# Value products of a head group as one step, two small operations moved from VectorE to GpSimd, and a new order

## The chip, the cores and the metric

The kernel runs on the 8 cores of one Trainium2 chip, all with the same program. Each core owns one tile of 128 tokens of the output; the time is that of the slowest core, in microseconds (us) on the device. Three runs of the kernel before took 142.16, 142.23 and 143.59 us; the median is 142.23 us.

## The reference, cut to what matters

```python
x = L0_attn_hidden_states                                   # 1 x 1024 x 256
x = x + 0.5 * ffn(layernorm(x))                             # mixture of 8 experts, the 2 best of each token
x = x + attention(layernorm(x))                             # 16 heads of 16 columns, softmax over 1024 keys
x = x + 0.5 * ffn(layernorm(x))                             # the same network and weights again

def ffn(x):
    weights = the softmax of the two highest router scores, 0 for the other experts
    hidden = silu(x @ gate) * (x @ up)                      # 8 experts x 96 columns
    return einsum('bsef,edf,bse->bsd', hidden, w_down, weights)

def holo_linear(x, basis, phase, amp):
    return (x @ basis.T) @ (amp * cos(phase)).T             # through 64 harmonics; for q, k, v and the output
```

## The kernel before, in words

Every core computes the first network for all 1024 tokens, in two blocks of four tiles, because attention needs the keys and values of all of them; the queries, the output projection and the second network it computes for its own tile alone. Products that need 32-bit accuracy are made of three products of a high and a low part.

**Attention** goes in items: an item is one head against one block of 512 keys, so there are 32 (16 heads times 2 blocks), and four items in a row are a group (8 groups). For an item, TensorE computes a *maximum product* (`MAX`, L1071: one matmul, queries against 512 keys), VectorE reduces it to the negative maximum (L795). For a group, `PARTS` (L797 to L805, on VectorE) makes two bfloat16 parts of the four negative maxima, `neg_cut`; in the second block it first takes the lower of the two blocks' values (L802). TensorE turns them (`TURN_MAX`, L1080), ScalarE copies them into two extra rows of the queries (L588), and only then can the group's *score products* (`SCORES`, L1093: four matmuls, keys by queries) run, since the extra rows subtract the maximum. ScalarE takes the exponential of each item (L595). The *value products* (`PV`, L1111) multiply the probabilities with the values: per group and key tile four products, one for each head, each filling 32 of the bank's 128 partitions; each leaves two records in the trace, so a step of one key tile shows as x8. Four key tiles add up in one bank. ScalarE copies the sum out (`PV_OUT`, L598), TensorE turns it (`TURN_PV`), VectorE gathers or divides.

**What sets the order.** There is no scheduler: one table, `stages`, is written out by hand, and every engine walks it from the first entry to the last and issues what that entry holds for it. Engines run in order and meet only by semaphores; so an entry's place sets the place of its instructions in each engine's own queue. `MAX` and `SCORES` have two banks each: product i waits until product i-2 has been read. A value step of a group waits for its four exponentials; `MAX` 16 and 24 wait for the second block's keys, which SyncE stacks by twelve transfers (L396), six for each half of the heads.

**The first network** goes through `G` and `U` (gate and up products, six of 128 hidden columns for each block, L877), `silu` on ScalarE (L572), the product of both on VectorE (L765), the router's weight on GpSimd (`WEIGH`, L446), a high part on ScalarE (L500) and a low part on VectorE (L700), and `DOWN` (L990). `U` number n of a block pair waits until VectorE has read `U` number n-2. Among these VectorE also has three steps of `HOLO` (L789 to L791), the cosines for attention, and TensorE the router's products for the second block (`ROUTE` 1, L929).

## Time and profile before

| | |
|---|---|
| median of 3 runs | 142.23 us |
| the profiled execution | 142.51 us |
| its span on the slowest core (core 5) | 140.7 us |
| spans of all cores | 138.0 to 140.7 us |
| TensorE busy, share of the span | 128.7 us, 91% |
| VectorE | 98.5 us, 70% |
| ScalarE | 73.5 us, 52% |
| GpSimd | 47.3 us, 34% |

The profiled execution takes 1.8 us more than the span of its slowest core: what lies before the first and after the last instruction. Engines work side by side, so busy times do not add up to the span; an engine matters where others wait for it. On core 5 the first network runs to about 82 us, attention from there to about 126 us, and the second network for the core's own tile to the end.

### The profile page before, as it was taken

The numbers are of one execution on the slowest core, as the hardware profiler recorded it, in microseconds if no ns is written. First come the engines' busy times: TensorE is split into PE (matmuls) and PEld (weight loads), VectorE is DVE, ScalarE is ACT, GpSimd is POOL, SyncE is SP. The second block draws the span as 40 slices with busy tenths as digits, with TensorE's granted clock in tenths as the row PEclk, the third lists the DMA queues.
The fourth block names the chain that finished last, engine by engine and source line by source line (L and its number), as shares of the span: only waits on it lengthen the run. The fifth ranks groups of instructions, "written<-read, shape, count | busy, mean of one in ns | idle before, by whom it ended". The sixth has DMA issues, their size and how long they took to land.

```text
span 140.7 us, 2800 instructions; the slowest of 8 cores (138.0 to 140.7 us)
## 1 busy us (share of the span) xinstructions
PE 128.7 (91%) x1038; PEld 100.2 (71%) x1038; DVE 98.5 (70%) x257; ACT 73.5 (52%) x145; POOL 47.3 (34%) x56
## 2 busy tenths in 40 slices
PE   5988899996799999999999998969999999989992
PEld 5977587884479999888798965546556655558981
DVE  0233999789897747747696498999888865354771
ACT  4007647571445033644857037698877888822340
POOL 4024989839963218673257020000000000001030
PEclk9999999999779999999999999999999999999999
DMA  3899910000500000000025750007710000000001
GB/s 82 66 265 406 326 73 0 0 2 0 129 20 5 0 0 2 9 2 5 0 62 155 204 146 1 5 7 210 196 41 0 5 0 5 0 5 0 0 0 40
DMA packets 7029, 8.70 MB, mean 62 GB/s; under 512 B 936, under 2 KB 5224, under 8 KB 7016
## 3 DMA queue, kind: packets, MB, share of 16 engines
q1 hardware_dynamic: 7016, 8.53, 21.9%
q8 instruction: 8, 0.13, 0.4%
q14 instruction: 5, 0.04, 0.1%
HBM read 4.27 MB, written 0.13 MB: 31 GB/s over the span
## 4 chain that ended last, share of the span: by engine, by line
PE 62%; DVE 15%; DMA 7%; ACT 5%; issue 5%; POOL 2%; SPq 2%; POOLq 1%; DVEq 0%
PE bank L877 19%; PE bank L990 10%; DMA x<-x_in 7%; PE bank L1111 7%; PE bank L1093 6%; PE bank L1071 5%; PE bank L896 3%; DVE feat L765 2%; PE bank L929 2%; PE bank L1159 2%; DVE xt_lo L716 2%; ACT many L595 1%; PE bank L908 1%; ACT qs L588 1%; PE bank L1139 1%
## 5 line engine op out<-in xcount | busy, mean ns | idle before, releaser
L795 DVE TENSOR_REDUCE neg_max<-bank 128x1 f32<-128x512 f32 x32 | 20.9, 685 | 3.3 <-PE bank L1071 3.1
L460 POOL TENSOR_TENSOR rstd<-var_eps,minus_half 128x4 f32<-128x4 f32 (+1 forms) x5 | 4.7, 945 | 49.7 <-DVE var_eps L642 44.5
L446 POOL TENSOR_TENSOR feat<-feat,route_w 128x512 f32<-128x512 f32 x12 | 17.8, 1498 | 10.3 <-DVE feat L765 5.8
L595 ACT ACTIVATE many<-bank 128x512 f32<-128x512 f32 x32 | 18.4, 598 | 3.3 <-PE bank L1093 1.6
L990 PE MATMUL bank<-down_hi,big 128*128 128x256 f32 x96 | 18.5, 284 | 0.2 <-DVE big L700 0.2
L908 PE MATMUL bank<-ident 128*128 128x128 f32 x100 | 15.4, 310 | 2.1 <-POOL minus_half L431 1.5
L908 PEld LDWEIGHTS bank<-ident 128*128 128x128 f32 x100 | 14.6, 225 | 2.4 <-POOL minus_half L431 1.5
L572 ACT ACTIVATE feat<-bank 128x512 f32<-128x512 f32 x12 | 7.2, 600 | 17.4 <-PE bank L877 14.3
L990 PEld LDWEIGHTS bank<-down_hi,big 128*128 128x128 f32 x96 | 15.2, 188 | 0.6 <-DVE big L700 0.4
L990 PE MATMUL bank<-down_lo,big 128*128 128x256 f32 x48 | 13.4, 278 | 0.0
L1111 PE MATMUL bank<-many,v_mem 128*32 128x128 f32 x256 | 12.8, 283 | 0.2 <-ACT many L595 0.2
L628 DVE BATCH_NORM_STATS2 stats<-x 128x6 f32<-128x256 f32 x16 | 6.3, 419 | 9.2 <-DMA x<-x_in 9.1
L1093 PE MATMUL bank<-qs,big 98*128 98x128 bf16 x128 | 12.2, 220 | 0.1
L700 DVE TENSOR_TENSOR big<-feat,big 128x512 fp32r<-128x512 f32 x12 | 11.5, 976 | 1.1 <-ACT big L500 1.0
L1071 PE MATMUL bank<-big,qs 96*128 96x512 bf16 x32 | 11.5, 385 | 0.3 <-DVE neg_max L795 0.2
L1093 PEld LDWEIGHTS bank<-qs,big 98*128 98x128 bf16 x128 | 8.2, 97 | 5.0 <-issue 3.3
L765 DVE TENSOR_TENSOR feat<-feat,bank 128x512 f32<-128x512 f32 x12 | 8.1, 682 | 4.8 <-PE bank L877 2.7
L500 ACT CAST big<-feat 128x512 fp32r<-128x512 f32 x12 | 7.3, 621 | 5.9 <-POOL feat L446 5.9
L877 PE MATMUL bank<-xt_hi,up_hi 128*128 128x512 f32 x24 | 7.6, 399 | 2.3 <-DVE feat L765 2.3
L990 PEld LDWEIGHTS bank<-down_lo,big 128*128 128x128 f32 x48 | 9.0, 188 | 0.1
L716 DVE TENSOR_TENSOR xt_lo<-bank,xt_hi 128x512 fp32r<-128x512 f32 (+2 forms) x11 | 6.2, 589 | 4.0 <-ACT xt_hi L518 4.0
L877 PE MATMUL bank<-xt_hi,gate_hi 128*128 128x512 f32 x24 | 8.4, 432 | 0.7 <-POOL gate_lo L466 0.7
(190 smaller groups left out, 268.8 us busy)
## 6 DMA issues: line engine op xcount, KB each, us to landing
big<-k_cut SPq DMA_DIRECT2D x24, 128.0 KB
many<-w_gate_in SPq DMA_DIRECT2D x3, 256.0 KB, 8.6
many<-w_up_in SPq DMA_DIRECT2D x3, 256.0 KB, 8.8
many<-w_down_in SPq DMA_DIRECT2D x1, 768.0 KB, 10.1
x<-x_in SPq DMA_DIRECT2D x2, 256.0 KB, 5.0
x<-x_in SPq DMA_DIRECT2D x1, 512.0 KB, 10.1
many<-v_mem SPq DMA_DIRECT2D x4, 128.0 KB, 2.3
qs<-q_cut SPq DMA_DIRECT2D x6, 64.0 KB, 2.0
```

Source lines behind the costliest of these rows:

```text
L446: pool.tensor_tensor(feat[:, n % NH, :], feat[:, n % NH, :], route_w[:, g % 2, :], ALU.mult).then_inc(weighed_s, 1)
L595: act.activation(probs[:, n % PROBS, :], scores_b[n % 2], ACT.Exp, scale=SCALE).then_inc(scores_read, 1)
L700: dve.tensor_tensor(hid[:, g % 2, 1, m, :], feat[:, n % NH, :], hid[:, g % 2, 0, m, :].bitcast(F32), ALU.subtract).then_inc(hid_lo_s, 1)
L716: dve.tensor_tensor(lo, seen_as(t_b[n], hi), hi.bitcast(F32), ALU.subtract).then_inc(t_free[t_bank[n]], 1)
L765: dve.tensor_tensor(feat[:, n % NH, :], feat[:, n % NH, :], ffn_banks(m)[1], ALU.mult).then_inc(gated_s, 1)
L795: dve.tensor_reduce(neg_max[:, n // GH, n % GH, :], max_b[n % 2], AX_X, ALU.max, negate=True).then_inc(max_read, 1)
L877: ins = pe.matmul(dst, stationary[a](dh), moving[b](dh), start=(c == 0), stop=(c == len(order) - 1))
L908: pe.matmul(banks8[st[2]][:, 0:P], ident[:, :], ident[:, :], start=True, stop=True)
L990: ins = pe.matmul(down_b[tile % 2][:, 0:D], hid[:, g, a, m, i * P:(i + 1) * P], (down_hi, down_lo)[b][:, m, :], start=(m == 0 and k == 0), ...
L1071: pe.matmul(max_b[i % 2], qs[0:PART_ROWS, h // HALF, h % HALF, :], ks[b][0:PART_ROWS, h, :], start=True, stop=True).then_inc(max_full, 1)
L1093: ins = pe.matmul(scores_b[i % 2][:, kt * P:(kt + 1) * P], ks[b][:, h, kt * P:(kt + 1) * P], qs[:, h // HALF, h % HALF, :], start=True, st ...
L1111: ins = pe.matmul(pv_b[g % 2][32 * j:32 * j + 32, 0:P], v1[:, b * BT + kt, hg * GH + j, :], probs[:, (GH * g + j) % PROBS, kt * P:(kt + 1) ...
```

## The change

1. A value step now holds all four key tiles of a group: 8 entries `("PV", g)` in the table take the place of 32 entries `("PV", g, kt)`, and TensorE issues 16 products in a row.
2. `PARTS`: GpSimd makes the two bfloat16 parts, by a copy and a subtraction with a wait on its own first step between. VectorE keeps the lower of two values for groups 4 to 7 and signals that with a semaphore of its own.
3. The table is in another order in all phases. Two warm-up products (one `WARM` entry of two) in the first network are gone.

The numbers of instructions for products, reductions and exponentials are the same.

```diff
-              ("MAX", 12), ("SCORES", 5), ("PV", 0, 1), ("SCORES", 6), ("MAX", 13), ("TURN_MAX", 2), ("PV", 0, 2),
...
+              ("MAX", 12), ("PV", 0), ("KEY_REST", 1, 1), ("SCORES", 6), ("MAX", 13), ("TURN_MAX", 2), ("OUT_W",),
...
+                elif st[0] == "PARTS":
+
+                    g = st[1]
+                    if g >= HG:
+                        pool.wait_ge(lower_s, g - HG + 1)
+                    else:
+                        pool.wait_ge(max_read, GH * (g + 1))
+                    pool.tensor_copy(neg_cut[:, g, :, 0], neg_max[:, g, :, 0]).then_inc(max_first_s, 1)
+                    pool.wait_ge(max_first_s, g + 1)
+                    pool.tensor_tensor(neg_cut[:, g, :, 1], neg_max[:, g, :, 0], neg_cut[:, g, :, 0], ALU.subtract
+                                       ).then_inc(max_parts_s, 1)
...
-                elif kind == "PARTS":
+                elif kind == "PARTS" and st[1] >= HG:
 
                     g = st[1]
                     dve.wait_ge(max_read, GH * (g + 1))
-                    if g >= HG:
-                        link(dve.tensor_tensor(neg_max[:, g, :, 0], neg_max[:, g, :, 0], neg_max[:, g - HG, :, 0], ALU.min))
-                    link(dve.tensor_copy(neg_cut[:, g, :, 0], neg_max[:, g, :, 0]))
-                    dve.tensor_tensor(neg_cut[:, g, :, 1], neg_max[:, g, :, 0], neg_cut[:, g, :, 0], ALU.subtract
-                                      ).then_inc(max_parts_s, 1)
+                    dve.tensor_tensor(neg_max[:, g, :, 0], neg_max[:, g, :, 0], neg_max[:, g - HG, :, 0], ALU.min
+                                      ).then_inc(lower_s, 1)
...
-                    _, g, kt = st
+                    g = st[1]
                     b, hg = g // HG, g % HG
...
+                    pe.wait_ge(scores_read, GH * (g + 1))
...
+                    for kt in range(BT):
+                        for j in range(GH):
+                            ins = pe.matmul(pv_b[g % 2][32 * j:32 * j + 32, 0:P], v1[:, b * BT + kt, hg * GH + j, :],
+                                            probs[:, (GH * g + j) % PROBS, kt * P:(kt + 1) * P],
+                                            start=(kt == 0), stop=(kt == BT - 1))
+                    ins.then_inc(pv_s, 1)
```

The order is seen at three places. **TensorE in attention**, from the maximum product of item 16 on before (L1071 a maximum product, L1111 value products, L1080 the turned maxima, L1093 score products):

```order
L1071 MATMUL bank0<-big,qs 128x512 [waits max_scores_read,k_stack_loaded10]
L1111 MATMUL bank5<-many,v_mem 32x128 [waits x_updated,scores_read]
L1111 MATMUL bank5<-many,v_mem 32x128 x3
L1071 MATMUL bank1<-big,qs 128x512 [waits max_scores_read]
L1111 MATMUL bank5<-many,v_mem 32x128 x4
L1080 MATMUL bank6<-ident_bf,neg_cut 2x128 [waits t_free6,max_parts_ready]
L1080 MATMUL bank6<-ident_bf,neg_cut 2x128 x3
L1093 MATMUL bank2<-qs,big 128x128 [waits scores_read,t_free6]
L1093 MATMUL bank2<-qs,big 128x128 x3
L1071 MATMUL bank0<-big,qs 128x512 [waits max_scores_read]
L1111 MATMUL bank5<-many,v_mem 32x128 x4
```

and in the change around the value step of group 2 (L1077, L1117, L1086, L1099 are the same lines there; L902 is a turning):

```order
L902 MATMUL bank7<-ident,feat 128x128 [waits t_free7,pv_read]
L1099 MATMUL bank3<-qs,big 128x128 [waits scores_read,t_free7]
L1099 MATMUL bank3<-qs,big 128x128 x3
L1077 MATMUL bank1<-big,qs 128x512 [waits max_scores_read]
L1086 MATMUL bank6<-ident_bf,neg_cut 2x128 [waits t_free6,max_parts_ready]
L1086 MATMUL bank6<-ident_bf,neg_cut 2x128 x3
L1117 MATMUL bank4<-many,v_mem 32x128 [waits pv_read,scores_read]
L1117 MATMUL bank4<-many,v_mem 32x128 x15
L1077 MATMUL bank0<-big,qs 128x512 [waits max_scores_read,k_stack_loaded11]
```

Value products stood between maximum and score products in pieces of four, and now stand in one piece of sixteen. Over the whole program they stood in 27 separate pieces and stand in 8.

**TensorE in the first network**, from the turned router weights of block 0 (`spread`) to the last up product of the block (bank3, `U` 5), before:

```order
L896 MATMUL bank6<-ident,spread 128x128 [waits t_free6,spread_ready]
...
L877 MATMUL bank2<-xt_hi,up_hi 128x512 [waits gated_ready,weight_lo_ready]
L877 MATMUL bank2<-xt_hi,up_hi 128x512
L877 MATMUL bank2<-xt_hi,up_lo 128x512 x2
L877 MATMUL bank2<-xt_lo,up_hi 128x512 x2
L877 MATMUL bank3<-xt_hi,up_hi 128x512 [waits gated_ready,weight_lo_ready]
L877 MATMUL bank3<-xt_hi,up_hi 128x512
L877 MATMUL bank3<-xt_hi,up_lo 128x512 x2
L877 MATMUL bank3<-xt_lo,up_hi 128x512 x2
L929 MATMUL bank7<-xt_hi,router 16x512 [waits hi_part_ready,t_free7,weight_lo_ready]
```

and in the change:

```order
L902 MATMUL bank6<-ident,spread 128x128 [waits t_free6,spread_ready]
L902 MATMUL bank6<-ident,spread 128x128 x3
L935 MATMUL bank7<-xt_hi,router 16x512 [waits hi_part_ready,t_free7,weight_lo_ready]
...
L883 MATMUL bank0<-xt_hi,gate_hi 128x512 [waits silu_ready,weight_lo_ready]
...
L883 MATMUL bank1<-xt_hi,gate_hi 128x512 [waits silu_ready,weight_lo_ready]
...
L883 MATMUL bank3<-xt_hi,up_hi 128x512 [waits gated_ready,weight_lo_ready]
L883 MATMUL bank3<-xt_hi,up_hi 128x512
```

The four router products of block 1 (L929, now L935) stood behind `U` 5 and now stand ahead of it; `U` 4 (bank2) has gone ahead of the turned weights.

**GpSimd**, from the last layer norm of the first network on (L458 is the power of the layer norm), in the change; before, nothing stood between the two L458:

```order
L458 TENSOR_TENSOR rstd<-var_eps,minus_half 128x4 [waits xn_by_scalar_ready,xn_ready,var_ready]
L493 CAST neg_cut<-neg_max 128x4 [waits max_scores_read]
L495 TENSOR_TENSOR neg_cut<-neg_max,neg_cut 128x4 [waits max_first_part_ready]
...
L493 CAST neg_cut<-neg_max 128x4 [waits lower_max_ready]
L495 TENSOR_TENSOR neg_cut<-neg_max,neg_cut 128x4 [waits max_first_part_ready]
...
L458 TENSOR_TENSOR rstd<-var_eps,minus_half 128x1 [waits xn_by_scalar_ready,xn_ready,var_ready]
```

There are eight such pairs, four behind VectorE's reductions and four behind its lower-of-two.

## Rows read from the trace of the kernel before

**Rows 1.** The page: its first line, and the chain that ended last, by engine.
```profile
span 140.7 us, 2800 instructions; the slowest of 8 cores (138.0 to 140.7 us)
...
PE 62%; DVE 15%; DMA 7%; ACT 5%; issue 5%; POOL 2%; SPq 2%; POOLq 1%; DVEq 0%
```

**Rows 2.** Span and mean granted TensorE clock of two cores.
```profile
core 1: 138.0 us, clock 1.000
...
core 5: 140.7 us, clock 0.988
```

**Rows 3.** Busy by stretch: length, PE, PEld, DVE, ACT, POOL, clock, DMA, GB/s.
```profile
86.28:101.08 14.80, 13.20 (x124) 8.47 (x123) 13.26 (x25) 12.29 (x23) 0.00 (x0) 1.00 0.32 89
101.08:117.32 16.24, 16.23 (x241) 9.16 (x237) 12.96 (x32) 12.71 (x26) 0.00 (x0) 1.00 0.07 19
117.32:124.07 6.75, 6.45 (x122) 3.89 (x120) 3.21 (x17) 5.07 (x11) 0.00 (x0) 1.00 0.01 2
```

**Rows 4.** Timeline of TensorE, core 5, attention: start, us, engine, line, operation.
```profile
115.30 0.39 PE L1071 MATMUL bank<-big,qs 96*128 96x512 bf16 x1
115.52 0.39 PE L1093 MATMUL bank<-qs,big 98*128 98x128 bf16 x4
115.84 0.43 PE L1111 MATMUL bank<-many,v_mem 128*32 128x128 f32 x8
116.20 0.39 PE L1071 MATMUL bank<-big,qs 96*128 96x512 bf16 x1
...
123.28 0.86 PE L1111 MATMUL bank<-many,v_mem 128*32 128x128 f32 x24
124.07 0.33 PE L896 MATMUL bank<-ident,xn 128*128 128x128 f32 x1
```

**Rows 5.** The page: the exponentials on ScalarE.
```profile
L595 ACT ACTIVATE many<-bank 128x512 f32<-128x512 f32 x32 | 18.4, 598 | 3.3 <-PE bank L1093 1.6
```

**Rows 6.** Timeline of core 5, first feed-forward network, VectorE and TensorE.
```profile
32.28 1.40 DVE L790 TENSOR_SCALAR v_mem<-v_mem 128x512 f32<-128x512 f32 x1
...
35.29 0.67 DVE L765 TENSOR_TENSOR feat<-feat,bank 128x512 f32<-128x512 f32 x1
...
36.11 0.70 PE L877 MATMUL bank<-xt_hi,up_hi 128*128 128x512 f32 x2 [2.27 <-DVE feat L765]
```

**Rows 7.** Timeline of core 2: the same step, GpSimd idle.
```profile
31.30 0.43 DVE L790 TENSOR_SCALAR v_mem<-v_mem 128x512 f32<-128x512 f32 x1
```

**Rows 8.** The chain in order of time, core 5: four router products.
```profile
16.52 0.92 PE bank L929 x4
```

**Rows 9.** Busy time of a stretch, core 5: from the end of the stall.
```profile
36.11:42.80 6.69, 6.69 (x22) 4.59 (x23) 5.71 (x6) 3.90 (x8) 5.02 (x4) 0.74 0.33 78
```

**Rows 10.** Core 1: its stall in the waits, then the same stretch.
```profile
PE bank L877 <- DVE feat L765: 2.4, 1, 2.4
...
34.59:39.70 5.11, 5.11 (x22) 3.84 (x23) 4.91 (x5) 3.76 (x8) 5.06 (x4) 1.00 0.44 103
```

**Rows 11.** Timeline of VectorE, core 5: the parts of one group of maxima.
```profile
104.69 0.16 DVE L802 TENSOR_TENSOR neg_max<-neg_max 128x4 f32<-128x4 f32 x1
104.89 0.17 DVE L803 CAST neg_cut<-neg_max 128x4 bf16<-128x4 f32 x1
105.09 0.17 DVE L804 TENSOR_TENSOR neg_cut<-neg_max,neg_cut 128x4 bf16<-128x4 f32 x1
105.17 1.28 DVE L795 TENSOR_REDUCE neg_max<-bank 128x1 f32<-128x512 f32 x2
```

**Rows 12.** Timeline of GpSimd, core 5: its small steps.
```profile
9.85 0.22 POOL L466 TENSOR_TENSOR router<-router_in,router 128x16 fp32r<-128x16 f32 x1 [7.43 <-ACT router L512]
...
82.56 1.01 POOL L460 TENSOR_TENSOR rstd<-var_eps,minus_half 128x4 f32<-128x4 f32 x1 [5.00 <-DVE var_eps L644]
```

**Rows 13.** Timeline of core 5: loads of the second keys, and maximum product 16.
```profile
93.61 8.68 SPq L396 DMA_DIRECT2D big<-k_cut  x12
...
101.08 0.38 PE L1071 MATMUL bank<-big,qs 96*128 96x512 bf16 x1
```

More of the change, by code:

```diff
@@ L275, in macaron_block @@
         max_parts_s = sem("max_parts_ready")
+        lower_s, max_first_s = sem("lower_max_ready"), sem("max_first_part_ready")
         scores_full, scores_read = sem("scores_full"), sem("scores_read")
@@ L1096, in _ @@
                 elif kind == "PV":
-                    _, g, kt = st
+                    g = st[1]
                     b, hg = g // HG, g % HG
-                    if kt == 0:
-                        pe.wait_ge(scores_read, GH * (g + 1))
-                        if hg == 0:
-                            for i in (2 * b, 2 * b + 1):
-                                freed(pe, t_no[("VALUE", i, 0)])
-                        if g < 2:
-                            pe.wait_ge(x_s, TILES - 1 + g)
-                        else:
-                            pe.wait_ge(pv_read, g - 1)
-                    for j in range(GH):
-                        ins = pe.matmul(pv_b[g % 2][32 * j:32 * j + 32, 0:P], v1[:, b * BT + kt, hg * GH + j, :],
-                                        probs[:, (GH * g + j) % PROBS, kt * P:(kt + 1) * P],
-                                        start=(kt == 0), stop=(kt == BT - 1))
-                    if kt == BT - 1:
-                        ins.then_inc(pv_s, 1)
+                    pe.wait_ge(scores_read, GH * (g + 1))
+                    if hg == 0:
+                        for i in (2 * b, 2 * b + 1):
+                            freed(pe, t_no[("VALUE", i, 0)])
+                    if g < 2:
+                        pe.wait_ge(x_s, TILES - 1 + g)
+                    else:
+                        pe.wait_ge(pv_read, g - 1)
+                    for kt in range(BT):
[4 more added lines that the diff above has]
+                    ins.then_inc(pv_s, 1)
                 elif kind == "TURN_PV":
```

74 lines of the change are left out of this document (35 added, 39 removed), and 15 rows, old and new, of the table stages.

## The prediction

> **What bounds the kernel now.** I read the page first, then the clocks, the chain of waits, the busy time by stretch, and the timelines of the places where the order moves. Against the span of 140.7 us the chain that ended last lies on TensorE for 62% of it [rows 1]; core 5 is the slowest, with a mean clock of 0.988, and core 1 the quickest, with 1.000 [rows 2]. Attention divides in three stretches [rows 3]: from the last token transposes to maximum product 16 (14.80 us), from there to the last reduction (16.24 us), and on to the end of the value products (6.75 us). In the second, TensorE is busy 16.23 of 16.24 us while VectorE and ScalarE are busy 12.96 and 12.71: TensorE is the bound, with some 3.4 us of room under it. In the first no engine is full (13.20, 13.26, 12.29 of 14.80): that is a chain through the second block's keys. In the third TensorE has 6.45 of 6.75.
>
> **Value products.** The timeline of TensorE [rows 4] gives the price of a piece by the distances between starts. Maximum to score product: 0.22 us (115.30 to 115.52). Score product to value product: 0.32 (to 115.84). A piece of 8 records to the next maximum product: 0.36 (to 116.20). A piece of 24: 0.79 (123.28 to 124.07). So 8 further records add (0.79 - 0.36)/2 = 0.215, and the first 8 cost 0.36, that is 0.14 for leaving the piece; entering costs the score product 0.32 - 0.23 (taking a score product at 0.23, near the 0.22) = 0.09. One piece costs 0.23 on top of its work. There are 27 pieces, afterwards 8: 19 x 0.23 = 4.4 us less on TensorE. What of this reaches the end is decided by stretch:
>
> First stretch. Before it holds 4 pieces with 4 steps of a key tile, now 2 pieces with 8: TensorE -2 x 0.23 + 4 x 0.215 = +0.4, and the value projection of the last tiles moves out, so about level. VectorE loses two `PARTS` of about 0.4 [rows 11]. The second keys leave by SyncE's queue: 12 issues in 8.68 us from 93.61 [rows 13], so the first six are issued at 97.95; they had landed by 101.08, where product 16 ran. That product can come 0 to 1.1 us sooner, if VectorE brings it there; I take **-0.5**.
>
> Second stretch. 14 pieces with 16 steps become 2 with 8: 12 x 0.23 + 8 x 0.215 = 4.5, so TensorE needs 11.7. VectorE: four groups' parts leave, 4 x 0.4: 11.4. ScalarE: two exponentials fewer (0.598 each [rows 5]), one copy of values more, taken at the same 0.6: 12.1. ScalarE becomes the fullest, and the stretch can't be under 12.1 (-4.1). Three queues within 0.7 us of each other, each with two banks of slack, won't mesh without waits; before, one was full and two at 80%. I add 0.8: **-3.3**.
>
> Third stretch. 9 pieces with 12 steps become 4 with 16: -5 x 0.23 + 4 x 0.215 = -0.3; two more score products (+0.4). The last group's value step now comes whole behind its last exponential, where before three quarters of a queue lay ready: score record 0.39 [rows 4] plus exponential 0.60, less some 0.3 of turnings in between: +0.7. Sum +0.8; two exponentials more on ScalarE (5.07 + 1.2 = 6.3) fit in. That the first pieces run while ScalarE drains takes 0.2 back: **+0.6**. Attention: -0.5 - 3.3 + 0.6 = **-3.2 us**.
>
> **Parts on GpSimd.** On VectorE copy and subtraction run from 104.89 to 105.26 [rows 11]. On GpSimd no such step is in the trace. The small ones are a subtraction of 128x16 with 0.22 us and the power of 128x4 with 1.01 us [rows 12]; a step costs between these, and with two handoffs of at most 0.2 (my estimate; VectorE's own from step to step is 0.03) the pair takes 0.6 to 2.4 us. I take 0.8: subtraction and copy are the kind of the 0.22 row. Groups 2, 4, 6 and 7 have a whole value step or several products between last reduction and turning, over 1.5 us; groups 0, 1, 3 and 5 have less, but there VectorE holds two unread banks (1.28 us for two reductions [rows 11]). So at 0.8 nothing is paid beyond the 0.8 of meshing. The Trainium skill, "GPSIMD Engine Reference", section on performance versus the Vector engine, speaks against such a move: an elementwise operation on two inputs takes about twice VectorE's time on GpSimd. By it a step would be 0.34 and the pair 1.1 instead of 0.8, and the sum would lose perhaps 0.3 at group 1, whose turning stands ahead of the key products; the row of 0.22 for sixteen columns makes me stay with 0.
>
> **The first network.** On core 5 TensorE stands still 2.27 us before 36.11, until VectorE has read up product 3 at 35.29, late because the cosine steps ahead of it took 1.40 us each [rows 6]; the same step took 0.43 on core 2 with GpSimd idle [rows 7]. The change puts the four router products (0.92 us [rows 8]) into this gap instead of behind it, and a warm-up pair goes. VectorE's queue up to up product 3 is unchanged, so it comes no later unless the cosines wait for the sine, which now sits behind two weight copies on ScalarE. Gain between 0 and 2.27; I take the 0.92 and 0.3 for weights handed over sooner: **-1.2**.
>
> The clock. After that stall core 5 ran 6.69 us at a mean of 0.74 of the 2.4 GHz, so partly at 1.2 [rows 9]; core 1, after a stall of 2.4 us, did the same work in 5.11 at 1.00 [rows 10]. The fall costs 1.58 us and comes on some cores only. With the stall halved it should come on fewer. The bounds are 0 and -1.6; I take **-0.6**, since the slowest of eight cores counts. The Trainium skill, "TensorE: Matmul & The Clock Gate", section on why this matters for kernels, says that pauses between bursts of matmuls bring the low clock back; by it alone the shorter pause gives the whole 1.6 back and the sum would be 1.0 lower, but core 1's longer pause at full clock shows that a pause of that size does not settle it.
>
> The second network has the same products in the same order on TensorE; VectorE takes gate before up in the first third. It saves at most the 0.42 us of a step; I count 0. Initial loads and SyncE's queue are in the same order: 0.
>
> **The sum.** -3.2 - 1.2 - 0.6 = -5.0. The profiled execution took 142.51 us for a span of 140.7; its successor would take 137.5. The median of the runs is 0.3 lower than that execution, so the prediction is **137.2 us**. All gains whole (-4.4 in attention, -2.27, -1.6) would give 134.0; the least of each (attention -1.5, 0, 0) 140.7.
>
> **Rivals.**
> *ScalarE, VectorE or the keys take over.* The second stretch is then filled with waits: maximum product 16 stays at 101.08 because the keys land just there, and the group chain (reduction, parts, turning, copy, scores) keeps half of the 4.1. For it: three engines within 0.7 us. Against: room of 3.4 us now. Attention -1.2 instead of -3.2, and the first network's clock not regained: 142.2 - 1.2 - 1.2 = 139.8. Chance 13%.
>
> *The parts come late: slower.* If a GpSimd step costs what the power costs (1.01), the pair takes 2.4 us, 1.6 more than I took, and fails its cover at groups 0, 1, 3 and 5 by about 1.1 each: +4.4, giving 141.6. TensorE then pauses at the heads of groups, and each fall of the clock adds 1.6: one fall 143.2, two 144.8. It decides from about 0.9 us a step. For it: of the small GpSimd rows the one of the same shape is 1.01, and a VectorE step beside GpSimd took three times as long [rows 6, 7]. The Trainium skill's "GPSIMD Engine Reference", specifications, says the two share their SBUF interfaces, for VectorE operations with two SBUF inputs; the trace agrees with its 1.40 against 0.43. Against: the reductions read a bank, not SBUF, and a power is another kind of work. Chance 9%.
>
> *The new order hurts the first network.* The cosines wait for the late sine, the stall and the fall of the clock stay, and one more core pays a fall: the 1.8 of the first network is lost and 1.6 added: 140.6. For it: that stretch hangs on the luck of GpSimd beside VectorE. Against: the router products are there to fill it. Chance 10%.
>
> *Joining the value steps doesn't shorten them.* If the 0.23 were not the cost of changing kind but of waiting for probabilities, the long steps would wait as well. For it: pieces of 8 are the rule, long ones few. Against: the piece of 24 took 0.79. Then only the first network gains: 140.6. Chance 6%.
>
> **How the numbers follow.** The forecast has 62%, with 135.0 to 139.3 as its own range. With the first rival and half of the last two the range from 135.0 to 140.8 holds 8 in 10; below it only nearly all gains whole, above it late parts or a bad order. A change under 1% (1.4 us) can't be told from none. Faster by over 1% (under 140.8): 62 + 13 + half of the last two (8) = 83%. Within 1%: the other half (8) and 4 of the late parts = 12%. Slower by over 1%: late parts with more than one fall of the clock, 5%.
>
> **What would show it.** In the trace afterwards: value products in pieces of 32 records of 0.36 + 3 x 0.215 = 1.0 us; the stretch from maximum product 16 to the last reduction 12 to 13 us instead of 16.24, TensorE below full and ScalarE above 90% in it; the CAST and subtraction on GpSimd near 0.2 us each, and no idle of TensorE before the turned maxima over 0.3; less than 1.4 us of idle before up product 5. The prediction is wrong if TensorE stays full in that stretch, if GpSimd's steps are near 1 us, or if the clock falls on more cores than now.

## The result

The changed kernel takes **136.09 us** (median of 135.91, 136.07, 136.12 and 148.70), the kernel before, run beside it, 142.77. Some runs are slower, as the 148.70, in which the cores of one die show a clock of 0.82 to 0.86; the ratios leave slower runs out. Here the ratio is 0.9525, with a 95% interval from 0.945 to 0.960. Forecast were 137.2 us with a range from 135.0 to 140.8.

The page of the profile after, its first line, its clock line and its chain by engine:

```profile
span 134.1 us, 2800 instructions; the slowest of 8 cores (131.8 to 134.1 us)
...
PEclk9999999999999999999999999999999999999999
...
PE 69%; DVE 9%; ACT 6%; DMA 6%; POOL 4%; issue 4%; SPq 0%; DVEq 0%; POOLq 0%
```

More of the chain lies on TensorE than before (69% against 62% [rows 1]). The span is 6.6 us shorter than the 140.7 of before.

**Three landmarks** divide every run here, all of them starts of TensorE rows: G, the first gate product; D, the last down product of the first network; E, what follows the last value product. Core 0 after, timeline of TensorE:

```profile
14.32 0.90 PE L883 MATMUL bank<-xt_hi,gate_hi 128*128 128x512 f32 x2 [0.33 <-ACT xt_hi L527]
...
76.52 0.28 PE L996 MATMUL bank<-down_hi,big 128*128 128x256 f32 x1
...
116.47 1.08 PE L1117 MATMUL bank<-many,v_mem 128*32 128x128 f32 x32 [0.28 <-ACT many L604]
117.48 0.49 PE L914 MATMUL bank<-ident 128*128 128x128 f32 x2
```

And core 5 before, where E is the row of 124.07 [rows 4]:

```profile
14.36 0.53 PE L877 MATMUL bank<-xt_hi,gate_hi 128*128 128x512 f32 x1 [0.70 <-POOL gate_lo L466]
...
80.67 0.28 PE L990 MATMUL bank<-down_hi,big 128*128 128x256 f32 x1
```

| slowest core, us | before, core 5 | after, core 0 | difference | forecast |
|---|---|---|---|---|
| start to G | 14.36 | 14.32 | 0.0 | 0 |
| G to D | 66.31 | 62.20 | -4.1 | -1.8 |
| D to E | 43.40 | 40.96 | -2.4 | -3.2 |
| E to the end | 16.6 | 16.6 | 0.0 | 0 |

The 4.1 has two parts. Cores 1, 3 and 6 of before, whose clock never fell, took 64.65 to 65.03; all eight cores after took 62.06 to 62.57. So the order gives 2.6, and the fall of the clock on core 5 cost 1.5 (66.31 less 64.8). Of the 2.6, about 0.4 is no saving: both kernels issue the same warm-up products, but two of them, at some 0.2 us each, stood between G and D before and stand behind D now. D to E agrees within 0.05 us on all eight cores of both kernels, which makes it the sharpest measure of what happens in attention.

The three stretches of attention after, which answer to [rows 3] (length, then busy PE, PEld, DVE, ACT, POOL, clock, DMA, GB/s):

```profile
82.17:96.64 14.47, 13.21 (x150) 8.83 (x151) 12.49 (x20) 11.96 (x23) 1.18 (x4) 1.00 0.31 84
96.64:109.34 12.70, 12.54 (x185) 8.60 (x186) 10.95 (x22) 11.38 (x23) 1.56 (x8) 1.00 0.12 32
109.34:117.48 8.14, 7.20 (x158) 5.39 (x146) 3.59 (x17) 6.46 (x15) 0.39 (x2) 1.00 0.01 2
```

The second is 3.54 us shorter, the first 0.33, the third 1.39 longer. TensorE's 12.54 of 12.70 is as full as before. Records of 0.38 stand at distances of 0.22, so that a row can cover up to 0.16 us of standing still behind it; but no wait of TensorE is listed in the second stretch, while ScalarE and VectorE both wait for TensorE there (line waited for: total, times, longest):

```profile
ACT many L604 <- PE bank L1099: 1.5, 4, 0.9
DVE neg_max L804 <- PE bank L1077: 1.7, 4, 0.6
```

So TensorE still bounds the second stretch. It has also taken on work that stood in the first stretch before, the value projection of the last tiles, 0.56 us from its first product to the maximum product behind it:

```profile
98.83 0.36 PE L1046 MATMUL bank<-holo_hi,res_v 128*128 128x256 f32 x1
...
99.39 0.39 PE L1077 MATMUL bank<-big,qs 96*128 96x512 bf16 x1
```

The parts on GpSimd, core 0, groups 0 and 1, and the first turning behind them:

```profile
80.89 0.19 POOL L493 CAST neg_cut<-neg_max 128x4 bf16<-128x4 f32 x1 [1.46 <-DVE neg_max L804]
81.16 0.20 POOL L495 TENSOR_TENSOR neg_cut<-neg_max,neg_cut 128x4 bf16<-128x4 f32 x1
81.46 0.38 PE L1086 MATMUL bank<-ident_bf,neg_cut 128*2 128x128 bf16 x4 [0.40 <-issue]
...
86.53 0.38 PE L1086 MATMUL bank<-ident_bf,neg_cut 128*2 128x128 bf16 x4 [0.40 <-POOL neg_cut L495]
```

The pair takes 0.47 us (80.89 to 81.36), with 0.08 between its two steps; one copy of the eight took 0.58 instead of 0.19. Two turnings of eight wait 0.40 us each, where the same two waited 0.59 and 0.17 before; for the other six the waits show nothing.

### The profile page after: what moved, and what is told of

Read it like the earlier page. It is cut to its first block, busy times and chain, and to the rows that moved or that the text cites. A ratio compares the mean times of both kernels' runs of the same rounds, so it can differ in the third digit from the quotient of the medians.

```text
span 134.1 us, 2800 instructions; the slowest of 8 cores (131.8 to 134.1 us)
## 1 busy us (share of the span) xinstructions
PE 123.7 (92%) x1038; PEld 100.8 (75%) x1038; DVE 94.2 (70%) x241; ACT 73.0 (54%) x145; POOL 51.8 (39%) x72
## 4 chain that ended last, share of the span: by engine, by line
PE 69%; DVE 9%; ACT 6%; DMA 6%; POOL 4%; issue 4%; SPq 0%; DVEq 0%; POOLq 0%
PE bank L883 23%; PE bank L996 10%; DMA x<-x_in 6%; PE bank L1117 5%; PE bank L902 5%; PE bank L1077 5%; PE bank L914 5%; PE bank L1099 4%; POOL feat L444 3%; PE bank L1144 3%; DVE big L709 2%; ACT many L604 2%; PE bank L1164 2%; PE bank L1086 2%; DVE neg_max L804 2%
## 5 line engine op out<-in xcount | busy, mean ns | idle before, releaser
L709 DVE TENSOR_TENSOR big<-feat,big 128x512 fp32r<-128x512 f32 x12 | 12.5, 1038 | 0.6 <-ACT big L509 0.2
L1077 PE MATMUL bank<-big,qs 96*128 96x512 bf16 x32 | 12.0, 386 | 0.3
L493 POOL CAST neg_cut<-neg_max 128x4 bf16<-128x4 f32 x8 | 1.9, 238 | 26.4 <-DVE neg_max L804 15.6
L1099 PE MATMUL bank<-qs,big 98*128 98x128 bf16 x128 | 11.3, 219 | 0.4 <-ACT many L604 0.4
L458 POOL TENSOR_TENSOR rstd<-var_eps,minus_half 128x4 f32<-128x4 f32 (+1 forms) x5 | 4.7, 944 | 17.2 <-DVE var_eps L651 11.4
L1099 PEld LDWEIGHTS bank<-qs,big 98*128 98x128 bf16 x128 | 8.7, 98 | 3.5 <-issue 1.7
L1117 PE MATMUL bank<-many,v_mem 128*32 128x128 f32 x256 | 8.7, 276 | 0.5 <-ACT many L604 0.5
```

Of the source, the lines that this page charges most:

```text
L709: dve.tensor_tensor(hid[:, g % 2, 1, m, :], feat[:, n % NH, :], hid[:, g % 2, 0, m, :].bitcast(F32), ALU.subtract).then_inc(hid_lo_s, 1)
L1077: pe.matmul(max_b[i % 2], qs[0:PART_ROWS, h // HALF, h % HALF, :], ks[b][0:PART_ROWS, h, :], start=True, stop=True).then_inc(max_full, 1)
L1099: ins = pe.matmul(scores_b[i % 2][:, kt * P:(kt + 1) * P], ks[b][:, h, kt * P:(kt + 1) * P], qs[:, h // HALF, h % HALF, :], start=True, st ...
L1117: ins = pe.matmul(pv_b[g % 2][32 * j:32 * j + 32, 0:P], v1[:, b * BT + kt, hg * GH + j, :], probs[:, (GH * g + j) % PROBS, kt * P:(kt + 1) ...
```

## The experiments

I read D to E and G to D on all eight cores first, then the time. "Fallen" is a core whose granted clock was below 0.98 in some slice of 2 us between 30 and 50 us.

| kernel | ratio to before (95%) | G to D, not fallen | fallen cores | D to E |
|---|---|---|---|---|
| before | 1 | 64.65 to 65.03 | 4 of 8 | 43.38 |
| the change | 0.9525 (0.945 to 0.960) | 62.06 to 62.57 | 0 | 40.95 |
| value steps joined alone | 1.0074 (1.0037 to 1.0112) | 64.59 to 65.33 | 5 | 44.06 |
| parts on GpSimd alone | none | 64.84 to 65.35 | 5 | 43.29 |
| change, parts on VectorE | 0.9561 (0.9506 to 0.9616) | 62.15 to 63.17 | 0 | 41.19 |
| change, late copies on VectorE | 0.9575 (0.9521 to 0.9630) | 62.14 to 63.56 | 0 | 40.93 |
| new first network alone | 0.9775 (0.9713 to 0.9838) | 62.14 to 62.60 | 0 | 43.38 |
| new attention alone | 0.9923 (0.9874 to 0.9972) | 64.77 to 65.51 | 4 | 41.56 |
| change, router product behind | 0.9607 (0.9568 to 0.9646) | 62.12 to 63.24 | 0 | 40.95 |
| before, wait filled | 1.0085 (1.0037 to 1.0133) | 65.86 to 67.01 | 0 | 43.39 |
| change, value steps in halves | 0.9647 (0.9586 to 0.9708) | 62.12 to 63.38 | 0 | 42.50 |
| change, value steps in pieces | 0.9881 (0.9847 to 0.9915) | 62.15 to 63.16 | 0 | 45.32 |
| before, router product ahead | 0.9995 (0.9955 to 1.0035) | 64.60 to 65.55 | 2 | 43.39 |
| before, router and gate ahead | 1.0122 (1.0064 to 1.0181) | 65.84 | 7 | 43.39 |

On core 0 of before and on core 4 of the "router behind" kernel the clock fell once near 14 to 20 us, while the inputs came in; there G to D is 67.85 and 65.16, 2.9 more than on their neighbours. The range of each row leaves that core out. D to E is the median; core 0 of the kernel in pieces, whose clock fell inside attention (see the wait and the clock), is left out.

**Joining alone.**

```diff
-("PV", 0, 0) ... ("PV", 0, 1) ... ("PV", 0, 2) ... ("PV", 0, 3)
+                                                   ("PV", 0)      # so for all 8 groups, nothing else moved
```

> The kernel before with one part of the change: the four steps of each value group are joined into one, at the place of the last of the four; parts and order stay. My theory: a separate piece of value products costs 0.23 us, 19 pieces go, TensorE was the bound of attention, so attention (first token transpose to last value product) falls from 37.8 us to 34.5 to 36 us and the time by 1.8 to 3.3 us, to about 140 us. The rival (the joining does not shorten anything by itself, the gain comes from the new order that it allowed) expects 142 to 143 us.

27 pieces became 8 and D to E became 0.68 us *longer*; the kernel took 143.2 to 144.0 us, where about 140 was expected. Core 6 of this kernel, timeline around its value step of group 4, all engines:

```profile
115.62 1.08 PE L1105 MATMUL bank<-many,v_mem 128*32 128x128 f32 x32
116.64 0.39 PE L1065 MATMUL bank<-big,qs 96*128 96x512 bf16 x1
...
116.83 0.60 ACT L589 ACTIVATE many<-bank 128x512 f32<-128x512 f32 x1 [0.97 <-PE bank L1105]
...
117.07 0.69 DVE L789 TENSOR_REDUCE neg_max<-bank 128x1 f32<-128x512 f32 x1 [1.09 <-PE bank L1065]
117.57 0.38 PE L1087 MATMUL bank<-qs,big 98*128 98x128 bf16 x4 [0.21 <-ACT many L589]
...
118.42 0.38 PE L1074 MATMUL bank<-ident_bf,neg_cut 128*2 128x128 bf16 x4 [0.47 <-DVE neg_cut L798]
```

While TensorE spends 1.0 us on the value step, both followers stand idle for as long. VectorE's next maximum product is queued behind the step. ScalarE has a score bank to read, but no place to write: the probabilities have room for two groups (`PROBS = 2 * GH`), and an exponential of group g waits until the value step of group g-2 is done. Then TensorE waits for what the two have not done, 0.21 us at a score product and 0.47 at the next turning. The listed waits of TensorE from D to E come to 2.5 us on core 1 of before and to 4.5 on core 5 here. That is 2.0 of the 5.1 us that have to be found (19 pieces at 0.23, and the 0.68); the rest must lie in distances too short for these lists, which is not shown. ScalarE's waits in attention say how it differs between kernels: joined alone, before (core 5), after (core 0), each the one or two rows of the exponentials:

```profile
ACT many L589 <- PE bank L1105: 1.9, 2, 1.0
ACT many L589 <- PE bank L1087: 1.4, 3, 0.7
```

```profile
ACT many L595 <- PE bank L1093: 1.6, 4, 0.8
ACT many L595 <- PE bank L1111: 1.0, 2, 0.7
```

```profile
ACT many L604 <- PE bank L1099: 1.9, 6, 0.9
```

Exponentials waited 1.0 us for value products before, 1.9 us joined alone, and not at all in the new order, which puts each whole step early enough. Joining in the old order put it where its last piece had been, as late as can be, and work that left TensorE came back as waits.

**Parts alone, and parts back.**

```diff
 before: + elif st[0] == "PARTS":  pool.tensor_copy(...); pool.tensor_tensor(...)   # DVE keeps the minimum
 change: - the same, both steps on dve again, PARTS directly behind the group's last MAX
```

> The kernel before with one part of the change: GpSimd makes the two parts of the maxima, VectorE keeps the lower of two; value steps and order stay. My theory: VectorE was not the bound where it loses 0.4 us a group, and the pair on GpSimd is 0.1 us longer than on VectorE, so within 0.4 us of the kernel before, 142.0 to 143. The rival (VectorE was a hidden bound of attention, since every maximum passes through it) expects a gain of 1 us or more.

> The changed kernel with the parts back on VectorE, each group's right behind its last reduction (group 0 behind the layer norm). In the new order the three engines are close together, so my theory expects some loss: 0.4 us a group on VectorE in the stretch from maximum product 16 to the last reduction is 1.6 us of work where 10.95 of 12.70 are busy; 136.3 to 137.3 us. The rival (the move is worth nothing, only joining and order count) expects 136.1 within 0.2.

D to E shows 0.09 us gained in the old order, 0.24 in the new. The times can't tell these from nothing: the ratios of the change and of the kernel with the parts on VectorE (0.9525 and 0.9561) have intervals that overlap almost wholly, and only two runs of the parts alone could be counted, too few for a ratio. By D to E the move is worth 0.1 to 0.25 us.

**Late copies off ScalarE.** The value copies of groups 4 to 7 (each now behind its value step in the table) and the last copy of turned maxima go to VectorE, which is busy only 3.59 of 8.14 us in the third stretch.

```diff
-elif kind == "PV_OUT":                     # act
+elif kind == "PV_OUT" and st[1] < HG:      # act; groups 4 to 7 and TURN_MAX 7: dve.tensor_copy
```

> The changed kernel with five copies moved from ScalarE to VectorE: the value sums of groups 4 to 7 (0.27 us each) and the turned maxima of group 7 (0.57). In the changed kernel ScalarE runs without a break from 110.2 to 114.6 us while VectorE is nearly idle, and TensorE waits for exponentials 0.4 us before a score product and 0.3 us before the last value step. If ScalarE bounds the last stretch of attention, 1.0 to 1.4 us of its work gone give 0.7 to 1.3 us: 134.8 to 135.4. If the chain from the last exponential is the bound whatever ScalarE does earlier, 136.1 within 0.3.

D to E 40.93 against 40.95: nothing. TensorE's waits for ScalarE in that stretch stayed 0.44 and 0.28 us. Copies are not what delays those exponentials.

**The two halves of the order.**

```diff
 first network alone:  new table up to ("LN", 3), then the old table and the old code
 attention alone:      old table up to ("LN", 3), then the new table and the new code
```

> The changed order up to the third normalization (entry LN 3), then the attention order and the attention code of the kernel before. My theory: the two parts of the gain add up, and the first part is 2.6 us from order alone plus up to 1.7 us because no core's clock falls any more. First gate product to the input transposes of tile 3: 67.7 to 68.3 us on all cores (before 70.3 to 73.5), transposes to the end of the last value step 37.8 as before, and the time 138.2 to 139.2 us. Rival: the gain in front of the attention is taken back by its first steps (the weight-side operations that the order has pushed later), so that the transposes come early and the last value step no earlier: 140.5 to 142 us.

> The order of before up to the entry LN 3, then the changed attention order with the joined value steps and the parts on GpSimd. My theory: the attention alone gives 2.5 us (transposes of tile 3 to the end of the last value step 35.3 us against 37.8), the stall of 2.3 us and the fall of the clock stay on several cores: 139.7 to 140.6 us. If the attention order needs the earlier start of the new first part, it stays at 37.0 or more and the time at 141.5 or more.

The first half gives all of the first network's gain (62.14 to 62.60, no fallen core) and leaves D to E at 43.38, the old value: 2.6 us plus the clock. The second half (141 us, where at most 140.6 was expected) gives 1.8 of the 2.4 us in attention; the first maximum product comes 1.70 us behind D, against 1.05 in the change, and that 0.65 is what is missing. It comes of the way the tables were joined. The warm-up products that moved across `("LN", 3)` stand in both halves of this table (1048 records of TensorE in all, against 1038 in before and in the change, and 1028 in the first half's kernel, which has lost them). Right behind D, this kernel (core 0) and the change (core 0):

```profile
80.05 1.27 PE L911 MATMUL bank<-ident 128*128 128x128 f32 x10
```

```profile
76.64 0.61 PE L914 MATMUL bank<-ident 128*128 128x128 f32 x4
```

Three products more, at some 0.2 us each, are the 0.6. Less these three, by this estimate, the attention order gives its 2.4 alone, so nothing here says that the two gains need each other: 2.6 + 2.4 = 5.0. On two of its eight cores a further 0.5 and 0.7 us went; there, and on no other core, a maximum product waits for the second block's keys, 0.5 us on core 3 and 0.3 on core 5:

```profile
PE bank L1074 <- DMA big<-k_cut: 0.5, 1, 0.5
```

**The router product.** In the change it stands ahead of up product 5; here it is put behind. And the reverse in the kernel before, first with the router product alone, then with gate product 0 of the second block too.

```diff
 change: -("ROUTE", 1) ahead of ("G", 0, 4)     +("ROUTE", 1) behind ("U", 0, 5)
 before: -("ROUTE", 1) behind ("U", 0, 5)       +("ROUTE", 1) ahead of ("U", 0, 5)
 before: the same, and ("G", 1, 0) ahead of ("U", 0, 5)
```

> The changed kernel with one entry moved: the router product of tile pair 1 behind the up product 5 of pair 0, where it can no longer fill the time before that product. The prediction's step says that the router products are what fills the wait (0.9 us of work): then a wait of up to 0.9 us stands before up product 5 and the time goes to 136.7 to 137.1 us. Rival: the gate products 4 and 5 ahead of it are cover enough, or the wait that the kernel before had there (VectorE's late read of the bank) is itself gone since VectorE's work is ordered anew: no wait, no change, 136.1 us within 0.3.

> The kernel before with one entry moved: the router product of tile pair 1 from behind up product 5 to right ahead of it, into the wait of 2.3 us for VectorE. Theory: 0.9 us of the wait is filled, first gate product to last down product 64.0 us on cores without a fall of the clock (64.8 before), and the clock still falls on some cores behind the 1.4 us that are left; 141.2 to 142 us. Rival: the wait belongs to a chain of VectorE that sets the pace of this part whatever TensorE does in it, so the time comes back as a wait further on: 64.8, no gain.

> The same with gate product 0 of tile pair 1 moved ahead too: 2.3 us of work in a wait of 2.3 us. Theory: this wait alone is the 2.6 us by which the new order's first part is shorter, so the first gate product to the last down product takes 62.5 to 63 us, no core's clock falls behind it, and the time is 138.5 to 139.5 us. Rival: VectorE sets the pace, the bank that the moved product needs is not free, and TensorE waits elsewhere for as long: 64 us or more, 141 us or more, though the clock may hold.

TensorE's waits between 30 and 44 us of core 0, change with the router product behind (line waited for: total, times, longest):

```profile
PE bank L880 <- DVE feat L771: 0.6, 1, 0.6
```

The wait that was expected is there, and G to D is still 62.2: it was given back further on. The reverse says the same. On core 1 of "before, router product ahead", timeline:

```profile
33.92 0.70 PE L874 MATMUL bank<-xt_hi,up_hi 128*128 128x512 f32 x2 [1.32 <-DVE feat L762]
...
39.59 0.39 PE L987 MATMUL bank<-down_hi,big 128*128 128x256 f32 x1 [0.64 <-DVE big L697]
```

The wait of 2.4 has shrunk to 1.32 and a new one of 0.64 stands before the down products; G to D is 64.60, as before. With the gate product ahead too the wait before up product 5 is gone and 1.7 us stand before down products, and G to D is 65.84 on the one core without a fall (144.0 to 144.9 us, where 139.5 at most was expected). What fills TensorE's wait is of no use here: **in the old order TensorE follows VectorE through this part, and the wait only says where it catches up.** The new order has done away with the waits themselves: from G to D the listed ones come to 3.1 to 3.3 us on the unfallen cores 1, 3 and 6 of before and to 0.5 on all eight cores after.

VectorE's queue in the same place, core 3 of before (G at 14.45) and core 0 after (G at 14.32):

```profile
30.82 1.40 DVE L789 TENSOR_TENSOR v_mem<-v_mem 128x512 f32<-128x512 f32 x1
32.25 1.40 DVE L790 TENSOR_SCALAR v_mem<-v_mem 128x512 f32<-128x512 f32 x1
33.68 1.64 DVE L791 TENSOR_TENSOR v_mem<-v_mem 128x512 f32<-128x512 f32 x1
35.24 0.68 DVE L765 TENSOR_TENSOR feat<-feat,bank 128x512 f32<-128x512 f32 x1
```

```profile
30.62 0.68 DVE L798 TENSOR_TENSOR v_mem<-v_mem 128x512 f32<-128x512 f32 x1
31.33 0.43 DVE L799 TENSOR_SCALAR v_mem<-v_mem 128x512 f32<-128x512 f32 x1
31.79 1.68 DVE L800 TENSOR_TENSOR v_mem<-v_mem 128x512 f32<-128x512 f32 x1
33.40 0.67 DVE L774 TENSOR_TENSOR feat<-feat,bank 128x512 f32<-128x512 f32 x1
```

The three cosine steps take 2.85 us on all eight cores after and 4.5 to 4.7 on five of eight before, and up product 3 is read 1.7 us sooner, counted from G. The first down product comes 2.1 us sooner. But quick cosines alone are not the cause, since the old order had them on some cores and gained nothing: on cores 2, 4 and 7 of before they took 2.86, began 0.9 us later, and the first down product came only 0.8 us sooner than on core 3. On the two cores of this kind that kept their clock (core 1 of "parts on GpSimd alone", core 6 of "new attention alone") that 0.8 was lost again behind it: G to D 65.35 and 65.13, no better than with slow cosines. VectorE's next three low parts took 1.1 us longer where the cosines had been quick, core 2 and core 3 of before:

```profile
36.51 4.97 DVE L700 TENSOR_TENSOR big<-feat,big 128x512 fp32r<-128x512 f32 x3
```

```profile
38.40 3.88 DVE L700 TENSOR_TENSOR big<-feat,big 128x512 fp32r<-128x512 f32 x3
```

The new table also moves the low parts and GpSimd's weighting among the gate and up products. Which of the moves removes the waits is not isolated; that is the open end of this half.

**The wait and the clock.**

```diff
 before: ("U", 0, 4), +("WARM", 18, 4), ("U", 0, 5)
```

> The kernel before with 72 products of TensorE without a use (18 times four with 128 columns, about 4 us if they ran at the end to end rate, less where they overlap the wait) put where TensorE waits 2.3 us for VectorE in the first network. If the fall of the clock on some cores hangs on this pause, the clock stays at 1.000 on all cores, the time from first gate product to the transposes of tile 3 loses its spread of 1.3 to 3.2 us between cores; the time is that of before less 1.5 plus what the products cost beyond the pause (about 1.5): 142 to 143. If the fall hangs on something else (the earlier waits at the load of x, chance), it stays on 4 or more of the 8 cores and the time is 143.5 to 145.

The expectation miscounts: the entry is 18 products, which leave 36 records, and they took 3.93 us (32.26 to 36.19, core 0):

```profile
32.26 4.18 PE L905 MATMUL bank<-ident 128*128 128x128 f32 x36
36.19 0.71 PE L874 MATMUL bank<-xt_hi,up_hi 128*128 128x512 f32 x2
```

No core's clock fell (0 of 8). The mean clocks of all counted runs say it with more cores: below 0.99 were 154 of 288 cores of before, 1 of 32 with the wait filled, and none of 24 in the change. G to D is 1.1 to 1.7 us above the 64.8 of before's unfallen cores on seven cores and 2.2 on the eighth, near the 1.6 by which the filling is longer than the wait; so the time did not improve, but that the falls hang on TensorE's standing still is shown.

The other kernels fit this. With waits of 2.0 to 2.4 us before up product 5 the clock fell behind it on 15 of 27 cores (four kernels). With that wait at 0.6 to 1.5 us and others of 0.4 to 1.0 beside it, on 5 of 13; three of these are cores 2, 4 and 7 of before itself, which stood still 0.9 us before the turned weights, 0.6 before up product 5 and 1.0 before a down product, and fell at 42 us. So half the wait in one piece does not spare a core. With 1.7 us before the down products, on 7 of 8. With none there above 0.5, or one of 0.6 to 0.9 alone, on 0 of 64.

In attention the kernel in pieces shows the same: its cores stand still 0.98 us before a score product, and on core 0 the clock fell behind that, at 114 us, and stayed at 0.50 to the end (D to E 49.40). A core with a mean clock of 0.952 is in six of that kernel's eleven runs; its ratio of 0.9881 is from the other five.

A fallen core, core 4 of "joined alone" (length, then busy PE, PEld, DVE, ACT, POOL, clock, DMA, GB/s):

```profile
34.00:36.00 2.00, 0.97 (x2) 0.83 (x3) 2.00 (x4) 0.00 (x0) 2.00 (x2) 0.73 0.23 52
36.00:38.00 2.00, 2.00 (x6) 1.28 (x5) 0.56 (x1) 1.62 (x3) 2.00 (x2) 0.50 0.89 206
38.00:40.00 2.00, 2.00 (x9) 1.33 (x8) 1.97 (x3) 0.86 (x2) 1.54 (x2) 0.91 0.02 4
```

0.50 is 1.2 GHz, and it comes after TensorE has stood still and while it is busy again. In this kernel the five fallen cores took 65.98 to 66.28 from G to D, the other three 64.59 to 65.33: 1.1 us. The Trainium skill ("TensorE: Matmul & The Clock Gate", section on why this matters for kernels) says that pauses between bursts bring the low clock back; the runs agree, with the addition that a pause of 2.0 to 2.4 us does so on about half of the cores.

**Pieces in the new order.** Value steps of the change cut again, other TensorE products between the pieces: 15 pieces, and 24.

```diff
 halves: ("PV", 1, 0), ("SCORES", 9), ("PV", 1, 1), ("MAX", 16) ...
 pieces: ("PV", 4, 0), ("SCORES", 24), ("PV", 4, 1), ("SCORES", 25), ("PV", 4, 2), ("TURN_PV", 2), ("PV", 4, 3) ...
```

> The changed kernel with the value steps of groups 0 to 6 cut in two halves, one other TensorE item between them: 15 pieces instead of 8. If the price of a piece lies on the path in the new order, 7 more at 0.23 us are 1.6 us: last down product of the first network to the end of the value steps 42.5 us against 40.95, and 137.7 us. Rival: the earlier halves fill waits of TensorE behind ScalarE and VectorE, and less than half of it arrives: 136.1 to 136.8 us.

> The changed kernel with value steps cut by key tile again (groups 0, 1, 4, 5 and 6 in four pieces, group 2 in two, 3 and 7 whole), other items of TensorE between them: 24 pieces instead of 8, nearly the 27 of the kernel before, in the new order of everything else. If each piece costs 0.23 us on the path, 16 more are 3.7 us: 44.6 us from the last down product to the end of the value steps and 139.8 us, a loss larger than the attention's whole gain. Rival: what mattered is the order, and the pieces cost what they cost in the kernel before, where joining them alone gained nothing: below 42 us and below 137 us.

7 more pieces cost 1.55 us in D to E (40.95 to 42.50), 0.22 each; 16 more cost 4.37 (to 45.32), 0.27 each. In the second case 1.2 us of it are longer waits, mostly for ScalarE (the listed ones on core 1 come to 3.5 us against 2.3), which leaves 0.20 a piece. The price of a piece is real and in the new order lies wholly on the path. And the new order with pieces (45.32) is 1.9 us *worse* than the old order with pieces (43.38). Side by side, D to E:

| | in pieces | joined |
|---|---|---|
| old order | 43.38 (27) | 44.06 (8) |
| new order | 45.32 (24) | 40.95 (8) |

Each half of the attention's change loses alone; together they gain 2.4. Two limits: the lower row also has the parts on GpSimd (0.1 to 0.25 us) and the two warm-up products that moved behind D, and its pieces stand where this one test put them; another placing of pieces in the new order may do better and was not tried.

## Why the prediction was right, and where its steps missed

**The price of a piece, 0.23 us: right.** Measured 0.22 and 0.27. The timeline after shows the value step at 1.01 us from start to start, 1.0 forecast. **That joining by itself shortens the path was not what the forecast said, but it had not asked what it would do without the order**, and gave "joining doesn't shorten" 6% as if joining and order were one thing. In the old order that rival is what happens, though by another way than it says: not the value step waits, but VectorE and ScalarE wait for it.

**Stretches of attention: -2.5 measured between the same marks, -3.2 forecast.** The second came out near in size (-3.54 against -3.3) but not by the step as written. ScalarE was to become the fullest engine and TensorE to need 11.7 us; TensorE is busy 12.54 of 12.70 and no wait of it is listed, ScalarE has 11.38 (90%), VectorE 10.95 (86%). The forecast let the value projection leave the first stretch and forgot that it enters the second (0.56 us), put a value copy at 0.6 where the trace of before has 0.27, and its allowance of 0.8 for meshing covered the difference. Its own sign of being wrong, TensorE full in that stretch, was there; that the number held is in part luck.

The first stretch gave 0.33 instead of 0.5. The term that was mis-sized is the third, +1.39 instead of +0.6. The +0.8 in it was 0.1 of work and 0.7 of waiting for the last group's exponential. Measured, TensorE's busy time grew by 0.75 (7.20 against 6.45) and its standing still by 0.64 (0.30 to 0.94), and "the first pieces run while ScalarE drains" (-0.2) did not hold. Before the last value step it waits 0.28 us; core 0, the wait that is half of the 0.94:

```profile
110.92 0.38 PE L1099 MATMUL bank<-qs,big 98*128 98x128 bf16 x4 [0.44 <-ACT many L604]
```

ScalarE has 6.46 us of work in that stretch against 5.07. Moving its copies away did nothing, so what would shorten it is open.

**Parts on GpSimd, 0 at a pair of 0.8 us: right in sum, off in size.** The pair takes 0.47. Yet no idle over 0.3 us before a turning was forecast, and two of 0.40 are there. The Trainium skill's rule of twice VectorE's time ("GPSIMD Engine Reference", performance versus the Vector engine) is not what this size shows: 0.20 against 0.17 for the subtraction of 128x4.

**The first network, -1.2: the step fell.** Measured -2.6, and not by the way it was put. The 0.92 us of router products that "fill the gap" are worth nothing, shown from both sides (router behind: same G to D; router ahead: same). The forecast looked at the engine that waits and costed what it could do meanwhile; the queue that it waited for was the one to cost. In the new order nearly all of TensorE's waits from G to D are gone (0.5 us left of some 3.2). "A warm-up pair goes" is not so: it moves behind D, worth 0.4 of the 2.6 there. "VectorE's queue up to up product 3 is unchanged, so it comes no later" held for the instructions and not for their durations: the cosines were quick on all cores afterwards, where [rows 6, 7] had both versions. By themselves quick cosines gained nothing in the old order, so which part of the new order is the cause stays open.

**The clock, -0.6: right in kind, too small.** Core 5 of before paid 1.5, and after no core pays. "With the stall halved it should come on fewer" was reasoned from a pause of 1.35 us, and no pause of that size is left. The reasoning itself is weak: in the trace of before, cores 2, 4 and 7 had only 0.6 us before up product 5, with waits of 0.9 and 1.0 us around it, and fell all the same. Core 1's long pause at full clock, taken as a reason to doubt, was one of the near half of the cores that are spared.

**The second network, 0: right**, 16.6 us from E to the end in both.

**Two smaller points.** The rival "joining the value steps doesn't shorten them" comes to 142.2 - 1.8 = 140.4, not 140.6. And the step that took 1.40 and 0.43 in [rows 6, 7] reads one tensor, not two, so it is not the case of two SBUF inputs for which the rival of the late parts cites it; the step ahead of it, which takes two inputs (L789), took 1.39 to 1.57 us on five cores of before and 0.68 on the other three.

**The sum.** In sum the steps missed by -1.4, -0.9 and +0.7; that the time was within 1.1 us of the forecast owes something to the third having the other sign, which is luck.

## What to carry to other kernels

Before joining small steps of the busiest engine, ask what stood between them and whom it fed, and what buffer the joined step frees and when: put late it starves the followers for its whole length, and only an order that stocks them up first and frees the buffer early turns the saved 0.2 us a piece into time. When an engine waits, cost the queue it waits for; here work moved into the wait changed nothing. When a test joins two halves of a table, count the instructions of each engine, since an entry that moved across the seam is there twice or not at all. And measure between landmarks on every core: here D to E agreed to 0.05 us between cores in nearly every kernel, where the time scatters by 0.5 to 1 us between runs.

## What was not expected of the hardware

A wait of TensorE of 2.0 to 2.4 us is followed by a spell at 1.2 GHz on 15 of 27 cores and not on the others, in the same program at the same place; with the wait filled by products of no use, on none of 8. It costs a core 1.1 to 1.5 us in most kernels and up to 2.5 with router and gate product ahead, and since the slowest of eight counts, nearly every run pays: in 33 of 36 counted runs of before, the slowest core was one with a clock below 0.99. An elementwise step of VectorE can take 0.43 or 1.40 us on different cores of one run, as GpSimd is idle or busy beside it. On core 2 of before GpSimd was between two steps from 30.59 to 31.61, when the quick version ran (31.30); on core 3 it was at work, but for 0.2 us, from 30.39 on, when the slow ones ran (30.82, 32.25):

```profile
29.24 1.35 POOL L466 TENSOR_TENSOR down_lo<-many,down_hi 128x512 fp32r<-128x512 f32 x1 [1.30 <-ACT down_hi L512]
```

```profile
30.39 1.28 POOL L466 TENSOR_TENSOR down_lo<-many,down_hi 128x512 fp32r<-128x512 f32 x1 [2.21 <-ACT down_hi L512]
```

In the changed kernel all eight cores have the quick version at the cosines, and a slower one at a copy ahead of them, which took 0.43 before:

```profile
28.53 0.97 DVE L764 COPY spread<-chosen 128x512 f32<-128x512 f32 x1
```
